# Interleaved partial sums and three fp32r passes for four of the seven groups of layer 0 in a CIN recommendation tower

## What was changed

The eight partial sums of a tile are laid out in interleaved pairs: the four chains of VectorE and the four columns of GpSimd's sum lie at a stride of two elements, and the fold reads pairs of neighbours. Groups 0, 2, 4 and 6 of layer 0 become three fp32r passes like those of layer 1: ScalarE writes the high half of z0 one slot after the product, VectorE subtracts it to get the low half three slots after the product, and TensorE runs high x high, low-weight x high and high x low where it ran the fp32 matmul. The halves have two buffers each. The weights' halves are made once at the start, the high one by ScalarE and the low one by VectorE.

```diff
+S_HIGH = [s + 1 for s in S_PAIR]
+S_LOW = [s + 3 for s in S_PAIR]
 S_ADD = [s + 6 for s in S_PAIR]
+SPLIT = (0, 2, 4, 6)
+HALVES_RING = 2
...
+        w0h = sb("w0h", [ROWS, GROUPS * H], FP32R)
+        w0l = sb("w0l", [ROWS, GROUPS * H], FP32R)
...
+        z0h = sb("z0h", [ROWS, HALVES_RING, COLS], FP32R)
+        z0l = sb("z0l", [ROWS, HALVES_RING, COLS], FP32R)
...
-        parts = sb("parts", [128, 2, 8, H])
-        chain = parts[:, :, 0:4, :]
-        prod_sum = parts[:, :, 4:8, :].rearrange("p t a h -> p t (a h)")
+        parts = sb("parts", [128, 2, 4, H, 2])
+        chain = [parts[:, :, i // 2, :, i % 2] for i in range(4)]
+        prod_sum = parts[:, :, 2:4].rearrange("p t a h i -> p t a i h")
...
+        def halves_free(engine, M, i):
+            if i >= HALVES_RING:
+                engine.wait_ge(l0_added, GROUPS * M + SPLIT[i - HALVES_RING] + 1)
+            elif M > 0:
+                engine.wait_ge(l0_added, GROUPS * (M - 1) + SPLIT[i - HALVES_RING] + 1)
...
+            def pairs(p, i):
+                return prod[:, p, i, :].rearrange("p (a i h) -> p a i h", a=2, i=2)
...
-                    nc.gpsimd.tensor_tensor(out=prod_sum[:, p, :], in0=prod[:, p, 0, :], in1=prod[:, p, 1, :],
+                    nc.gpsimd.tensor_tensor(out=prod_sum[:, p], in0=pairs(p, 0), in1=pairs(p, 1),
                                             op=ALU.add).then_inc(summed, 1)
...
-                        nc.gpsimd.tensor_tensor(out=prod_sum[:, p, :], in0=prod_sum[:, p, :], in1=prod[:, p, i, :],
+                        nc.gpsimd.tensor_tensor(out=prod_sum[:, p], in0=prod_sum[:, p], in1=pairs(p, i),
...
+            def high_half(M, i):
+                k, r = SPLIT[i], i % HALVES_RING
+                rows = GROUP_ROWS[k]
+                act.wait_ge(z0_made, GROUPS * M + k + 1)
+                halves_free(act, M, i)
+                nc.scalar.activation(z0h[0:rows, r, :], z0[0:rows, k % Z_RING, :], ACT.Copy).then_inc(z0h_made, 1)
...
+                        for i in range(len(SPLIT)):
+                            if prepares and s == S_HIGH[SPLIT[i]]:
+                                high_half(M + 1, i)
...
+            def low_half(M, i):
+                k, r = SPLIT[i], i % HALVES_RING
+                rows = GROUP_ROWS[k]
+                dve.wait_ge(z0h_made, len(SPLIT) * M + i + 1)
+                halves_free(dve, M, i)
+                nc.vector.tensor_tensor(out=z0l[0:rows, r, :], in0=z0[0:rows, k % Z_RING, :],
+                                        in1=z0h[0:rows, r, :].bitcast(FP32), op=ALU.subtract).then_inc(z0l_made, 1)
...
-                        add = chain[:, p, i, :]
+                        add = chain[i][:, p]
...
-                        out=chain[:, p, i, :], in0=u[:, i * H:(i + 1) * H], scalar=x0t[:, par, t, j:j + 1],
+                        out=chain[i][:, p], in0=u[:, i * H:(i + 1) * H], scalar=x0t[:, par, t, j:j + 1],
...
-                nc.vector.tensor_reduce(out=x2t[:, p, :], in_=parts[:, p].rearrange("p a h -> p h a"),
-                                        op=ALU.add, axis=AX.X).then_inc(x2_made, 1)
+                nc.vector.tensor_reduce(out=x2t[:, p, :], in_=parts[:, p].rearrange("p a h i -> p h a i"),
+                                        op=ALU.add, axis=AX.XY).then_inc(x2_made, 1)
...
+                        for i in range(len(SPLIT)):
+                            if prepares and s == S_LOW[SPLIT[i]]:
+                                low_half(M + 1, i)
...
             for k in range(GROUPS):
                 product(0, 0, 0, k)
+                if k in SPLIT:
+                    low_half(0, SPLIT.index(k))
...
-                nc.tensor.matmul(p_x1[:], w0[0:rows, k * H:(k + 1) * H], z0[0:rows, k % Z_RING, :],
-                                 start=(k == 0), stop=(k == GROUPS - 1)).then_inc(l0_added, 1)
+                if k in SPLIT:
+                    i = SPLIT.index(k)
+                    zh, zl = z0h[0:rows, i % HALVES_RING, :], z0l[0:rows, i % HALVES_RING, :]
+                    pe.wait_ge(z0h_made, len(SPLIT) * M + i + 1)
+                    nc.tensor.matmul(p_x1[:], w0h[0:rows, h], zh, start=first, stop=False)
+                    nc.tensor.matmul(p_x1[:], w0l[0:rows, h], zh, start=False, stop=False)
+                    pe.wait_ge(z0l_made, len(SPLIT) * M + i + 1)
+                    nc.tensor.matmul(p_x1[:], w0h[0:rows, h], zl, start=False, stop=final).then_inc(l0_added, 1)
+                else:
+                    pe.wait_ge(z0_made, GROUPS * M + k + 1)
+                    nc.tensor.matmul(p_x1[:], w0[0:rows, h], z0[0:rows, k % Z_RING, :],
+                                     start=first, stop=final).then_inc(l0_added, 1)
```

More of the change, by code:

```diff
@@ L144, in build @@
         w0_summed = sem("w0_summed")
+        w0h_made = sem("w0h_made")
+        w0l_made = sem("w0l_made")
         w1h_made = sem("w1h_made")
@@ L154, in build @@
         z0_made = sem("z0_made")
+        z0h_made = sem("z0h_made")
+        z0l_made = sem("z0l_made")
         l0_added = sem("l0_added")
@@ L388, in body @@
                             scale_quad(T, tt, q)
+            act.wait_ge(w0_summed, 1)
+            nc.scalar.activation(w0h[:], w0[:], ACT.Copy).then_inc(w0h_made, 1)
             step = F * H // W1_PARTS
@@ L399, in _ @@
             evac_x0t(0, 0, 0)
+            for i in range(len(SPLIT)):
+                high_half(0, i)
             evac_x1(0)
@@ L493, in _ @@
             dve.wait_ge(b1_in, 16)
+            dve.wait_ge(w0h_made, 1)
+            nc.vector.tensor_tensor(out=w0l[:], in0=w0[:], in1=w0h[:].bitcast(FP32), op=ALU.subtract).then_inc(w0l_made, 1)
             for k in range(GROUPS):
                 product(0, 0, 0, k)
+                if k in SPLIT:
+                    low_half(0, SPLIT.index(k))
             make_x1l(0, 0)
@@ L516, in add_group @@
                     pe.wait_ge(x0t_made, M + 1)
-                pe.wait_ge(z0_made, GROUPS * M + k + 1)
-                nc.tensor.matmul(p_x1[:], w0[0:rows, k * H:(k + 1) * H], z0[0:rows, k % Z_RING, :],
-                                 start=(k == 0), stop=(k == GROUPS - 1)).then_inc(l0_added, 1)
+                h = slice(k * H, (k + 1) * H)
+                first, final = k == 0, k == GROUPS - 1
+                if k in SPLIT:
[10 more added lines that the diff above has]
+                                     start=first, stop=final).then_inc(l0_added, 1)
             def bank_free(T, q):
@@ L634, in _ @@
             pe.wait_ge(eye_in, 16)
-            pe.wait_ge(w0_summed, 1)
             columns_on_partitions(0, 0)
+            pe.wait_ge(w0l_made, 1)
             for k in range(GROUPS):
```

## The program it belongs to

```python
B, F0, D = (512, 39, 16)
CIN = [128, 128, 128]
def _cin_layer(X0, Xi, W, b):
    Wr = W.reshape(H, F0_, Fi)
    return jnp.einsum('hjk,bjd,bkd->bhd', Wr, X0, Xi) + b[None, :, None]
...
e = jnp.stack([tbl_0[ids[:, 0]], ...], axis=1)      # 512 x 39 x 16
Xi = X0
for W, b in Ws:
    Xi = _cin_layer(X0, Xi, W, b)
    res.append(Xi.sum(axis=2))
z = jnp.concatenate(res, axis=1)
h = jnp.concatenate([z, dense_ctx], axis=1)
h = jnp.maximum(h @ W_top1 + b_top1, 0.0)
h = jnp.maximum(h @ W_top2 + b_top2, 0.0)
y = h @ W_top3
```

## Baseline

| what | value |
|---|---|
| median of 3 runs | 696.58 us (694.97 to 696.59) |
| the profiled execution's own time | 697.1 us, span 695.2 us |
| TensorE matmul busy | 651.2 us (94%) |
| VectorE busy | 566.9 us (82%) |
| ScalarE busy | 410.4 us (59%) |
| GpSimd busy | 444.2 us (64%) |
| granted TensorE clock, mean | 0.993 |

### One profiled run, no edit

How to read it: one execution, slowest core, us unless ns; L and a number is a source line. 1 busy time by engine, 2 the same in 40 slices (tenths; PEclk the granted TensorE clock), 3 DMA queues, 4 the chain that set the end, 5 groups by cost and what they waited for, 6 DMA issues and landing times.

```text
span 695.2 us, 10601 instructions
## 1 busy us (share of the span) xinstructions
PE 651.2 (94%) x2856; PEld 495.7 (71%) x2856; DVE 566.9 (82%) x1495; ACT 410.4 (59%) x1369; POOL 444.2 (64%) x372
## 2 busy tenths in 40 slices
PE   0079999999999999999999999999999999999997
PEld 0046777777778777777778877777778777777767
DVE  4039999999994599999995589999997479999980
ACT  3025767666663466767673476767674366767751
POOL 6746777777783377777775367777775366454440
PEclk9999999999999999999999999999999999999999
DMA  6246424040403103122221201313030300300000
GB/s 214 49 128 232 151 60 122 6 124 6 124 7 105 24 3 88 43 64 68 58 75 42 83 7 37 95 28 103 18 114 17 99 16 18 111 1 6 0 2 1
DMA packets 39055, 44.33 MB, mean 64 GB/s; under 512 B 17427, under 2 KB 22253, under 8 KB 38867
## 3 DMA queue, kind: packets, MB, share of 16 engines
q1 hardware_dynamic: 33363, 42.34, 20.0%
q0 software_dynamic: 5632, 1.31, 2.1%
HBM read 8.86 MB, written 0.00 MB: 13 GB/s over the span
## 4 chain that ended last, share of the span: by engine, by line
PE 88%; POOL 4%; DVE 3%; DMA 2%; issue 2%; SPq 1%; ACT 1%; POOLq 0%; DVEq 0%
PE p_u L541 20%; PE p_u L542 20%; PE p_u L543 20%; PE p_x L518 13%; PE p_tower L560 5%; PE p_g L551 5%; POOL emb L257 3%; DVE parts L449 1%; DVE x2t L457 1%; PE p_tower L587 1%; PE p_tower L573 1%; DMA emb<-table_in,idx_all 1%; PE p_tower L572 1%; PE p_tower L579 1%; PE p_x L508 1%
## 5 line engine op out<-in xcount | busy, mean ns | idle before, releaser
L331 ACT ACTIVATE prod<-p_u,x0t 128x128 f32<-128x128 f32 x1024 | 290.9, 369 | 140.4 <-PE p_u L543 140.1
L449 DVE SCALAR_TENSOR_TENSOR parts<-p_u,x0t,parts 128x128 f32<-128x128 f32 x1024 | 283.7, 343 | 50.4 <-PE p_u L543 50.3
L541 PE MATMUL p_u<-w1h,x1h 128*128 128x512 f32 (+1 forms) x640 | 303.9, 475 | 4.1 <-DVE x1l L426 2.3
L542 PE MATMUL p_u<-w1l,x1h 128*128 128x512 f32 (+1 forms) x640 | 250.4, 391 | 0.0
L543 PE MATMUL p_u<-w1h,x1l 128*128 128x512 f32 (+1 forms) x640 | 250.2, 391 | 0.0
L273 POOL TENSOR_TENSOR parts<-parts,prod 128x512 f32<-128x512 f32 x128 | 173.1, 1353 | 77.6 <-ACT prod L331 66.3
L257 POOL DMA_INDIRECT emb<-table_in,idx_all x176 | 181.3, 1030 | 51.2 <-issue 47.8
L541 PEld LDWEIGHTS p_u<-w1h,x1h 128*128 128x128 f32 x640 | 120.9, 189 | 52.6 <-issue 20.4
L268 POOL TENSOR_TENSOR parts<-prod 128x512 f32<-128x512 f32 x64 | 89.6, 1400 | 99.6 <-ACT prod L331 99.3
L542 PEld LDWEIGHTS p_u<-w1l,x1h 128*128 128x128 f32 x640 | 121.5, 190 | 42.8 <-issue 20.2
L543 PEld LDWEIGHTS p_u<-w1h,x1l 128*128 128x128 f32 x640 | 120.7, 189 | 25.8
(11 more groups left out here) (46 smaller groups left out, 204.6 us busy)
## 6 DMA issues: line engine op xcount, KB each, us to landing
fac_b<-xx SPq DMA_DIRECT2D x96, 234.0 KB
fac_a<-xx SPq DMA_DIRECT2D x48, 78.0 KB
emb<-table_in,idx_all POOLq DMA_INDIRECT x176, 2.5
g_all<-w_in SPq DMA_DIRECT2D x3, 832.0 KB, 9.8
xx<-xx SPq DMA_DIRECT2D x32, 78.0 KB
fac_b<-xx SPq DMA_DIRECT2D x16, 156.0 KB
w<-w_in SPq DMA_DIRECT2D x1, 2496.0 KB, 10.3
bd<-x0t SPq DMA_DIRECT2D x128, 10.0 KB, 2.1
```

What stands on the lines that cost most here:

```text
L331: last = nc.scalar.activation(dst[:, i * H:(i + 1) * H], u[:, i * H:(i + 1) * H], ACT.Copy, scale=x0t[:, par, t, j:j + 1])
L449: nc.vector.scalar_tensor_tensor(out=chain[:, p, i, :], in0=u[:, i * H:(i + 1) * H], scalar=x0t[:, par, t, j:j + 1], in1=add, op0=ALU.mult ...
L541: nc.tensor.matmul(u, xh, wh, start=True, stop=False)
L542: nc.tensor.matmul(u, xh, wl, start=False, stop=False)
```

## On the chip

Run time went down by 1.5%.

The changed kernel takes 684.63 us (median of 4 runs, 683.55 to 685.90) against 696.25 us before (the three runs of the table and one more): ratio 0.9845, 95% interval 0.9819 to 0.9872. That is 11.6 us less, where 8.6 were forecast; the time lies at the lower edge of the stated range.

What follows compares the result with a forecast made beforehand. TensorE was taken to bound the kernel once its quads run, busy 651.2 of 695.2 us. The terms summed as 696.6 - 8.8 - 0.7 + 1.3 - 0.4 = 688.0 us, range 684.5 to 692.0.

Steps and rivals of the forecast that it cites:

- Cheaper passes: TensorE, layer 0: three fp32r passes save 0.14 to 0.15 us a group; 60 steady groups give about -8.8 us.
- VectorE's load stays even: VectorE: 64 new subtractions add 44 us, folding in pairs (about 1.3 us, from 2.02) returns 44; near 567 us busy.
- The feared price of the stride of two: VectorE: fold stays 2.02 us, 1280 chain updates pay about 0.08 each; kernel about 760 us; chance of slower 0.05.
- Bank waits: TensorE's waits for banks: some of them shrink, about -0.4 us.
- The last fold on the chain that ends the kernel: VectorE's final fold, at the kernel's end: lies on the ending chain, so shortening it gives -0.7 us.
- The late start: Kernel start, nothing overlapping: the last group waits for one more copy and subtraction, about 0.69 us each, +1.3 us.

## Afterwards

### Why the prediction was right, and where its terms were off

The main cause: TensorE bounds the kernel, and four groups of layer 0 per macro became 0.15 us cheaper each, while the interleaved layout freed as much of VectorE as the new subtractions took. The shorter fold also ended waits of TensorE worth about 3.8 us. Neither half would have done it: with the passes alone the kernel took 714.9 us, 18.7 more than before; with the layout alone 694.1, 2.1 less (4.5 less among runs of equal mean clock); with both 684.6, 11.6 less.

- **Cheaper passes, -8.8 us predicted: right.** Start to start, three fp32r passes take 0.70 us and a fp32 matmul of the same size 0.86; 60 such groups in the steady part give about 9 us.
- **VectorE's load stays even: right.** Folding neighbours takes 1.21 us (1.3 predicted, 1.99 before), which returned 50.3 us (127.5 to 77.2) for 44.8 us of subtractions. The feared price of the stride of two did not come: a chain update took 339 ns after 343. With the passes kept and the partial sums laid out as before, VectorE is busy 36.71 of a macro's 37.20 us and sets the pace, so the even load is the condition for the gain.
- **Bank waits, -0.4 us predicted: the term that was mis-sized.** It measured about -3.8 us: 0.44 us in each of the last macro's four tiles and about 0.14 us in each of the 14 macros between the first and the last. The waits were visible before only in starts, since modelled matmul ends cover a late next matmul: the profile's list of waits put just 1.9 us down to VectorE's partial sums, 1.1 of it in the first tile. The new layout alone removed the same waits (a plain macro fell from 35.98 to 35.84 us, a tile of the last macro from 7.82 to 7.38), which shows that they came from the long fold.
- **The last fold on the chain that ends the kernel, -0.7 us: right in size, but mostly through another fold.** From the end of the last quad to the last layer-2 matmul it took 3.8 us instead of 4.5. About 0.6 of that lay where the layer-2 matmul right behind the last quad had waited for the fold of the tile before the last; the wait for the last fold itself cost only about 0.1, because TensorE had tower matmuls to run in the meantime. So the size agrees by luck: the last fold became 0.7 us shorter, but its own wait was not worth that.
- **The late start, +1.3 us predicted: 1.9 us at the first quad, but not carried to the end.** The first tile waits anyway: before, its chain leads back to the gathers and copies for the next macro, not to its own start, and VectorE began the next macro's first product at 52.6 us before and after the change. After the change the first tile took 9.4 instead of 11.0 us, so that 0.3 us was left at the second tile. With the first macro kept in fp32 the quads started 2.4 us earlier and the kernel took the same 684.9 us.
- **Not predicted: about 1.6 us given back at the end.** The clock stayed at 1.2 GHz for about 6.8 us instead of 3.4 in the last block's tower, which took 12.4 instead of 10.8 us.

In the two traces: -9.0 (passes) - 3.8 (bank waits) - 0.7 (last fold) + 0.45 (start: the 0.3 us, and 0.15 for the cheaper group inside the first tile, which the passes already count) + 1.6 (clock) = about -11.4, against -11.2 measured. What the forecast lacked is the bank waits, 3.4 us more than reckoned; the start, 0.9 us less, and the clock, 1.6 us more, partly cancel each other. That the time lies inside the stated range is in part luck: without those 1.6 us it would have been about 683.0 us, below the lower bound of 684.5.

With the passes alone, 701 us were expected and 714.9 measured, so only a quarter of the loss of 18.7 us was foreseen. A plain macro rose from 36.0 to 37.2 us instead of 36.5. A macro with a tower among its quads rose by 0.9 us (52.4 to 53.3 where the clock stayed up), and the quads started 1.6 us later.

The Trainium skill, on the page "SBUF — State Buffer", section "Door 1: The DMA port swizzle", says that consecutive accesses to one 16-byte line run at full bandwidth and that two per line are needed for that. The traces agree as far as they go: pairs of fp32 neighbours folded in 1.21 us, distant terms in 1.99, and chain updates at an 8-byte stride cost nothing extra (339 ns after 343).

### What to carry to other kernels

Before work is moved from the bounding engine to another one, add up the other engine's busy time per repeated stage, not over the span: here 2.2 us more of VectorE per macro turned an expected gain of 1.3% into a loss of 2.7%, and a change of layout that paid for it first made the gain. Read waits of a pipelined TensorE from the pitch of starts, because modelled ends hide short ones. A delay at the start is a cost only if the stage behind it does not wait for something else that the delay leaves in place.

### What the runs showed of the hardware

The 1.2 GHz stretches of TensorE vary from run to run of one kernel. The clock fell at the start of layer 1, in some of the three towers that lie among quads, and at the end of the last layer-2 matmul, just before TensorE waits 0.5 us for ScalarE's copy ahead of the last tower. A stretch lasted about 3.4 us, or twice that in some last towers, and 3.4 us of it cost about 1.6. The mean granted clock of 13 runs of the kernel before was 0.9948, of 10 runs with the layout alone 0.9906, of 4 runs of the changed kernel 0.9910. The span times one minus the clock gives about 3.6, 6.5 and 6.2 us lost, so the change pays back an estimated 2.5 us in this way. In the profiled executions all three kernels with the interleaved layout kept the low clock for 6.8 us in the last tower, and both without it for 3.4. But the layout is not shown to be the cause: the 4 runs with the passes alone, in the old layout, have a mean clock of 0.9918. Why it fell more often is open.
